# Two graph networks in one software pipeline: one hidden tile and half an aggregate move to other PSUM banks, and the normalisation's conversions are reordered

## The edit

Hidden tile 5 of each stage goes to the first aggregate bank psG[0]; the other seven rotate over the three psH banks. The second half of the second network's aggregate goes to psG[1] instead of psT. The second layer's first matmuls wait for one residual half at a time. VectorE normalises at the end of step 2 instead of in step 3. In windows of phases 0 and 1 (not `crowded`), ScalarE forms the high half before the fourth gelu instead of after it, and VectorE forms the low half ahead of the fourth `glo` instead of ahead of the fifth; in phase 2 these keep their places. The normalisation `norm(rr)` moves from step 4 to step 5 on ScalarE, and GpSimd starts the first product of the residual ahead of the inverse deviation. `LAG2 = 2` names the distance that the kernel before has too. The second network's dot products get scratch of their own (`lrl`, `lv`) instead of `nhl`. The cut diff:

```diff
 GB = 4
 HB = 3
+MG = 5
+LAG2 = 2
 SLOTS = 4
...
         return (k % PER) // SLOTS
-    def hid(k, m):
-        return (k * MF + m) % HB
+    def turn(it, k, m):
+        return (it * PER + k) * (MF - 1) + m - (m > MG)
+    def before(it, k, m):
+        n, i = divmod(turn(it, k, m) - HB, MF - 1)
+        return n * MF + i + (i >= MG) + 1
...
         psG = [bank(f"psG{i}") for i in range(2)]
         psT = bank("psT")
+        def hid(it, k, m):
+            return psG[0] if m == MG else psH[turn(it, k, m) % HB]
...
             def ffn1(it, k, m):
+                bank = hid(it, k, m)
                 l, h = layer(k), k % 2
                 if m == 0:
                     pe.wait_ge(hth_in, stage(it, k, 16, 16))
                     pe.wait_ge(htl_in, stage(it, k, 16, 16))
                     if isinstance(it, int) and it == 0 and k % SLOTS == 0:
                         pe.wait_ge(w_ok, 2 * l + 2)
-                if m >= HB or has(it, k - 1):
-                    pe.wait_ge(g_ok, stage(it, k, MF, m + 1 - HB))
+                if m == MG:
+                    if has(it, k + 1):
+                        pe.wait_ge(n_ok, stage(it, k + 1, 1, 1))
+                elif before(it, k, m) > 0:
+                    pe.wait_ge(g_ok, before(it, k, m))
                 n = 0
                 for c in range(KD):
                     for w, t in ((w1h, hth), (w1h, htl), (w1l, hth)):
-                        last = pe.matmul(psH[hid(k, m)][:], w[:, l, c, m * P:(m + 1) * P], t[h][:, c, :],
+                        last = pe.matmul(bank[:], w[:, l, c, m * P:(m + 1) * P], t[h][:, c, :],
                                          start=(n == 0), stop=(n == 3 * KD - 1))
...
                 l = layer(k)
-                if c == 0 and has(it, k - 1):
-                    pe.wait_ge(r_ok, stage(it, k - 1, 2, 2))
                 pe.wait_ge(g_ok, stage(it, k, MF, c + 1))
                 for b in range(GB):
+                    if c == 0 and b % 2 == 0 and has(it, k - 1):
+                        pe.wait_ge(r_ok, stage(it, k - 1, 2, 1 + b // 2))
                     for n, (g, w) in enumerate(((ghi, w2h), (ghi, w2l), (glo, w2h))):
...
                         if layer(k + 1) > 0:
                             pe.wait_ge(x_ok, stage(it, k - 3, 2, 2))
+                        if phase == 1 and has_group(it, q - 1):
+                            pe.wait_ge(l_low, group(it, q - 1, 2, 2))
+                            pe.wait_ge(l_high, group(it, q - 1, 2, 2))
                         aggregate(pts, xs[(k + 1) % SLOTS], agg_ps)
-                    if step < 2 and has(it, k - 1):
-                        ffn2(it, k - 1, MF - 2 + step)
+                    if step < LAG2 and has(it, k - 1):
+                        ffn2(it, k - 1, MF - LAG2 + step)
                     if step == 1 and has(it, k + 2):
...
                                 pe.wait_ge(max_ok, stage(it, k + 2, 1, 1))
                             pe.wait_ge(l_pt_ok, group(it, q - 1, 1, 1))
-                        else:
-                            pe.wait_ge(l_low, group(it, q - 1, 2, 1))
-                            pe.wait_ge(l_high, group(it, q - 1, 2, 1))
+                        elif has(it, k + 1):
+                            pe.wait_ge(n_ok, stage(it, k + 1, 1, 1))
                         for b in (2 * half, 2 * half + 1):
-                            last = pe.matmul(psT[:, b % 2 * D:(b % 2 + 1) * D], lpts[:, b, :], hl[:, b, :],
-                                             start=True, stop=True)
+                            last = pe.matmul((psT, psG[1])[half][:, b % 2 * D:(b % 2 + 1) * D], lpts[:, b, :],
+                                             hl[:, b, :], start=True, stop=True)
                         last.then_inc(l_agg, 1)
                     if step == 7 and has(it, k + 2):
                         pe.wait_ge(probs, stage(it, k + 2, 1, 1))
                         if phase == 0 and has_group(it, q - 1):
-                            pe.wait_ge(l_low, group(it, q - 1, 2, 2))
-                            pe.wait_ge(l_high, group(it, q - 1, 2, 2))
+                            pe.wait_ge(l_low, group(it, q - 1, 2, 1))
+                            pe.wait_ge(l_high, group(it, q - 1, 2, 1))
                         turn_probs(e1, pt_ps)
-                    if step >= 2 and has(it, k):
-                        ffn2(it, k, step - 2)
+                    if step >= LAG2 and has(it, k):
+                        ffn2(it, k, step - LAG2)
...
             def gelu(it, k, m):
                 act.wait_ge(ffn1_ps, stage(it, k, MF, m + 1))
-                for dst in (ghi[:, m, :], psH[hid(k, m)][:]):
-                    last = act.activation(dst, psH[hid(k, m)][:], ACT.Gelu, bias=b1col[:, layer(k), m:m + 1],
+                bank = hid(it, k, m)
+                for dst in (ghi[:, m, :], bank[:]):
+                    last = act.activation(dst, bank[:], ACT.Gelu, bias=b1col[:, layer(k), m:m + 1],
                                           scale=1.0 / WSCALE)
                 last.then_inc(gelu_ok, 1)
+            def high_part(it, k):
+                if has(it, k):
+                    act.wait_ge(n_ok, stage(it, k, 1, 1))
+                    act.activation(nhl[:, 0].rearrange("p c b d -> p b c d"),
+                                   yb[:].rearrange("p b (c d) -> p b c d", d=P), ACT.Copy).then_inc(n_hi, 1)
             def window(it, k):
                 q, phase = l1_of(k)
                 l1 = has_group(it, q)
                 if isinstance(it, int) and it == 0 and k == 0:
                     act.wait_ge(b1_ok, L)
+                crowded = l1 and phase == 2
                 for step in range(MF):
+                    if step == 3 and not crowded:
+                        high_part(it, k + 1)
                     if has(it, k):
                         gelu(it, k, step)
+                    if step == 3 and crowded:
+                        high_part(it, k + 1)
                     if step == 0 and phase == 0 and has_group(it, q - 1):
...
                         act.wait_ge(l_low, group(it, q - 1, 2, 2))
                         act.activation(ea[:], ea[:], ACT.Exp).then_inc(l_ea, 1)
-                    if step == 3 and has(it, k + 1):
-                        act.wait_ge(n_ok, stage(it, k + 1, 1, 1))
-                        act.activation(nhl[:, 0].rearrange("p c b d -> p b c d"),
-                                       yb[:].rearrange("p b (c d) -> p b c d", d=P), ACT.Copy).then_inc(n_hi, 1)
-                    if step == 4 and has(it, k - 1):
+                    if step == 5 and has(it, k - 1):
                         act.wait_ge(ln2_small, stage(it, k - 1, 4, 4))
...
                                              op0=ALU.mult, op1=ALU.add).then_inc(r_ok, 1)
+            def low_part(it, k):
+                if has(it, k):
+                    dve.wait_ge(n_hi, stage(it, k, 1, 1))
+                    dve.tensor_tensor(nhl[:, 1].rearrange("p c b d -> p b c d"),
+                                      yb[:].rearrange("p b (c d) -> p b c d", d=P),
+                                      nhl[:, 0].rearrange("p c b d -> p b c d"), ALU.subtract).then_inc(n_lo, 1)
             def residual_stats(it, k):
...
                         dve.wait_ge(kink_ok, stage(it, k + 2, 1, 1))
                         scores_and_max(rl, vv, nmax).then_inc(max_ok, 1)
-                    if step == 3 and has(it, k - 1):
-                        residual_stats(it, k - 1)
-                    if step == 3 and l1 and phase == 1:
-                        second_half(it, k, q, 1)
-                        dve.wait_ge(adj1_in, group(it, q, 16, 16))
-                        dve.tensor_scalar(mask1[:], adj1[:], 0.0, None, ALU.is_equal).then_inc(mask1_ok, 1)
-                    if step == 3 and has(it, k + 1):
+                    if step == 2 and has(it, k + 1):
                         if has(it, k):
...
                                                      mv1[:, b, 0:1], ln1[:, 1, b:b + 1], ALU.subtract, ALU.mult)
                         last.then_inc(n_ok, 1)
-                    if step == 4 and has(it, k + 1):
-                        dve.wait_ge(n_hi, stage(it, k + 1, 1, 1))
-                        dve.tensor_tensor(nhl[:, 1].rearrange("p c b d -> p b c d"),
-                                          yb[:].rearrange("p b (c d) -> p b c d", d=P),
-                                          nhl[:, 0].rearrange("p c b d -> p b c d"), ALU.subtract).then_inc(n_lo, 1)
+                    if step == 3 and has(it, k - 1):
+                        residual_stats(it, k - 1)
+                    if step == 3 and not crowded:
+                        low_part(it, k + 1)
+                    if step == 4 and crowded:
+                        low_part(it, k + 1)
+                    if step == 3 and l1 and phase == 1:
+                        second_half(it, k, q, 1)
+                        dve.wait_ge(adj1_in, group(it, q, 16, 16))
```

(26 more changed lines are left out.)

## The computation

```python
h = maximum(layernorm(x), 0)                       # x: (128, 128, 256) f32, adj: (128, 128, 128) int32
for l in range(3):                                 # first network
    s = leaky_relu(si[:, :, None] + sj[:, None, :] + attn_b[l], 0.2)   # si, sj = h @ attn_w halves
    h1 = layernorm(h + softmax(where(adj | eye, s, -inf)) @ h) * g1 + beta1
    ff = gelu(h1 @ W1[l] + b1[l]) @ W2[l] + b2[l]  # W1: 256x1024, W2: 1024x256
    h = layernorm(h1 + ff) * g2 + beta2
x = x + h
h = maximum(layernorm(x), 0)                       # second network
e = leaky_relu((h @ W.T) @ a1 + ((h @ W.T) @ a2).T, 0.2)
x = x + elu(softmax(where(adj == 0, -1e9, e)) @ h)
```

## Where the time went without the edit

| | |
|---|---|
| time, median of 3 | 2684.05 us (2683.79 to 2684.99) |
| the profiled execution | 2683.37 us, span 2681.2 us |
| TensorE matmuls busy | 2440.3 us, 91% |
| VectorE busy | 2129.0 us, 79% |
| ScalarE busy | 2038.1 us, 76% |
| GpSimd busy | 1677.6 us, 63% |
| mean granted TensorE clock | 0.978 |

### Its profile

One profiled execution on the slowest core, in us unless ns is written; L12 is line 12 of the kernel. 1 busy time (PEld: TensorE's weight loads), 2 busy tenths in 40 slices (PEclk: granted clock), 3 DMA queues, 4 the chain that ended last, 5 costly groups with the idle time before them and its releaser, 6 DMA issues.

```text
span 2681.2 us, 48311 instructions
## 1 busy us (share of the span) xinstructions
PE 2440.3 (91%) x16104; PEld 1693.3 (63%) x16104; DVE 2129.0 (79%) x7192; ACT 2038.1 (76%) x4202; POOL 1677.6 (63%) x1617
## 2 busy tenths in 40 slices
PE   2799999999999999999999999999999999999962
PEld 2576666666666666666666666666666666666641
DVE  3777898878888888888888788888888889877753
ACT  2577878778787888778787788878887888878753
POOL 2365766657765676667765577656775677656662
PEclk9899999999999999999999999999999999999985
DMA  5111221123211232112211222112321122111110
GB/s 171 32 24 25 64 64 29 25 52 75 52 36 26 43 84 44 30 35 70 65 36 25 52 68 60 29 28 48 79 48 28 37 64 64 35 34 44 44 36 32
DMA packets 299273, 129.89 MB, mean 48 GB/s; under 512 B 210960, under 2 KB 297744, under 8 KB 299024
## 3 DMA queue, kind: packets, MB, share of 16 engines
q1 hardware_dynamic: 299024, 126.81, 20.3%
HBM read 59.66 MB, written 16.78 MB: 29 GB/s over the span
## 4 chain that ended last, share of the span: by engine, by line
PE 56%; ACT 24%; DVE 15%; issue 2%; POOL 1%; DMA 1%; SPq 1%; POOLq 0%; DVEq 0%; ACTq 0%
PE psY L455 22%; PE psH L441 21%; PE psG L424 5%; DVE nhl L790 5%; ACT e L565 4%; ACT ghi L572 4%; ACT L572 3%; ACT L565 3%; DVE nhl L668 3%; ACT psH L572 3%; ACT nhl L616 2%; DVE glo L684 2%; PE psT L411 2%; PE psT L511 2%; PE psT L418 2%
## 5 line engine op out<-in xcount | busy, mean ns | idle before, releaser
L455 PE MATMUL psY<-w2h,ghi 128*128 128x256 f16 x3072 | 839.5, 273 | 98.7 <-DVE glo L684 85.1
L455 PE MATMUL psY<-w2h,glo 128*128 128x256 f16 x3072 | 838.3, 273 | 0.0
L455 PE MATMUL psY<-w2l,ghi 128*128 128x256 f16 x3072 | 838.2, 273 | 0.0
L572 ACT ACTIVATE ghi<-psH,b1col 128x512 f16<-128x512 f32 x768 | 529.3, 689 | 391.6 <-PE psH L441 380.7
L684 DVE TENSOR_TENSOR glo<-psH,ghi 128x512 f16<-128x512 f32 x768 | 525.3, 685 | 278.6 <-ACT psH L572 274.6
L441 PE MATMUL psH<-hth,w1h 128*128 128x512 f16 x1536 | 583.4, 380 | 5.8 <-DMA htl<-nhl 5.8
L441 PE MATMUL psH<-htl,w1h 128*128 128x512 f16 x1536 | 583.3, 380 | 0.0
L441 PE MATMUL psH<-hth,w1l 128*128 128x512 f16 x1536 | 583.0, 380 | 0.0
L572 ACT ACTIVATE psH<-psH,b1col 128x512 f32<-128x512 f32 x768 | 507.8, 661 | 0.0
L455 PEld LDWEIGHTS psY<-w2h,ghi 128*128 128x128 f16 x3072 | 300.5, 98 | 239.7 <-DVE glo L684 146.1
L455 PEld LDWEIGHTS psY<-w2l,ghi 128*128 128x128 f16 x3072 | 301.0, 98 | 89.7
(11 more groups left out here) (93 smaller groups left out, 4441.3 us busy)
## 6 DMA issues: line engine op xcount, KB each, us to landing
xin<-in_x_dram SPq DMA_DIRECT2D x32, 512.0 KB, 3.8
x<-in_x_dram SPq DMA_DIRECT2D x32, 512.0 KB, 5.0
out_dram<-ob SPq DMA_DIRECT2D x32, 512.0 KB, 2.9
adjin<-in_adj_dram SPq DMA_DIRECT2D x32, 256.0 KB, 3.9
adj<-in_adj_dram SPq DMA_DIRECT2D x32, 256.0 KB, 3.3
glo<-in_L_gnn_W_dram SPq DMA_DIRECT2D x3, 1024.0 KB, 4.9
ghi<-in_L_gnn_W_dram SPq DMA_DIRECT2D x3, 1024.0 KB, 5.1
hth<-nhl SPq DMA_TRANSPOSE x96, 3.0
```

Of the source, the lines that this page charges most:

```text
L455: last = pe.matmul(psY[b // 2][:, b % 2 * D:(b % 2 + 1) * D], g[:, c, b * P:(b + 1) * P], w[:, l, c, :], start=(c == 0 and n == 0 and b % ...
L572: last = act.activation(dst, psH[hid(k, m)][:], ACT.Gelu, bias=b1col[:, layer(k), m:m + 1], scale=1.0 / WSCALE)
```

## On the chip

Run time went up by 4.2%.

| | before | after |
|---|---|---|
| time, median | 2684.52 us (4 runs) | 2796.09 us (4 runs) |
| ratio to before | | 1.0416, 95% interval 1.0398 to 1.0434 |
| span of the profiled execution | 2681.2 us | 2793.1 us |
| TensorE matmuls busy | 2440.3 us | 2473.3 us |
| mean granted TensorE clock | 0.978 | 0.948 |

What follows compares the result with a forecast made beforehand. TensorE was taken as the bound: up to 67 us of added waiting, less 20 us of gains and some stall absorbed by sooner later gelus, gave about +20 us, so 2704 us, between 2655 and 2740.

Steps and rivals of the forecast that it cites:

- Which engine sets the pace: Steady part: TensorE does, idle about 4 us per three windows, mostly waiting for gelu low parts, 85.1 us over the run.
- the sixth bank removes no wait of its own: Second layer's wait at one step already asks for the low part the hidden bank needs at the next step.
- Where the loss lies: Window with the last network's dot products: later fourth low part adds up to 2.1 us per group, 67 us over 32.
- The dependence on ScalarE: Same window: VectorE idles about 1 us more, as ScalarE's high part must follow the exponential of 1.04 us.
- The length of VectorE's stretch: Same window: 8.7 us of work plus about 1 us idle, fourth low part ending about 1324.4 where 1322.27 was measured.
- The price of a wait: Dot-product window: up to 2.1 us of added TensorE waiting per group, counted as 67 us over 32 groups.
- The gains: Residual-half wait (13.0 us, perhaps half) and last network's second aggregate half's wait (8.2 us) shrink: at most some 20 us.
- The net of 20 us: Whole kernel: up to 67 us added, 20 us off, some stall absorbed by sooner later gelus; about +20 us expected.
- later gelus come sooner: Some of the added stall is absorbed because later gelus come sooner; no separate size given.

## Review

### Why the direction was right and the size and the range were wrong

The main cause: in the window with the second network's dot products (phase 1), VectorE now makes the fourth low part of the gelu output too late, mostly because one of its dot products is locked out while a GpSimd instruction of 2.45 us runs and takes 2.55 us instead of 0.42, and TensorE, which waits for that low part, comes back at half clock. With the change whole the kernel took 2796.1 us, against 2684.5 before. With nothing added but a wait that holds this one GpSimd instruction until the dot products are done, it took 2710.9 us: 85 of the 112 us.

**Which engine sets the pace, and that the sixth bank removes no wait of its own: borne out as far as runs reach.** The prediction had TensorE as the bound and the wait for the gelu's low part as most of its idle time. That wait went from 85.1 to 171.2 us and accounts for 86 of the 112 us. No run took the sixth bank alone, so that term was read from the code and isn't shown.

**Where the loss lies: right.** The prediction placed it in phase 1, where the low half of the normalised tile now precedes the fourth `glo`, and this part is no luck: with the lockout taken away the kernel was still 26 us slower than before. With the new order kept in phase 0 alone the kernel took 2685.2 us, so phase 1 carries all 111 us. The dependence on ScalarE was right too: VectorE waited 0.72 us for the high half there, where about 1 us had been forecast.

**The length of VectorE's stretch: the step that failed.** The prediction summed durations from the trace before: statistics, four dot products and a mask 3.54 us, low half 1.91 us, in all 8.7 us plus 1 us of idling, and a delay of 2.1 us. Those durations hold only beside the neighbours they had. The dot products had run while GpSimd did nothing large; moved behind the low half they meet GpSimd's second product for the residual. In the kernel before, the third dot product and GpSimd at that time:

```profile
1318.03 0.41 DVE L668 CUSTOM_DVE_ANT_0 nhl<-hl,uu 128x256 bf16<-128x256 f32 x1
```

```profile
1314.85 2.35 POOL L925 TENSOR_TENSOR ob<-ob,x 128x1024 f32<-128x1024 f32 x1
1317.64 0.23 POOL L869 TENSOR_SCALAR ln<-mv 128x4 f32<-128x4 f32 x1 [0.44 <-DVE mv L662]
1317.95 1.23 POOL L871 TENSOR_TENSOR ln<-ln,mhalf 128x4 f32<-128x4 f32 x1
```

In the kernel after, in the window read in detail:

```profile
1373.90 2.55 DVE L697 CUSTOM_DVE_ANT_0 lv<-hl,uu 128x256 bf16<-128x256 f32 x1
```

```profile
1373.71 2.45 POOL L978 TENSOR_TENSOR rb<-rb,rows 128x1024 f32<-128x1024 f32 x1
```

There the third dot product took 2.55 us, one of the four did so in 25 of the 32 groups, and the mean over all 128 second-half dot products was 0.839 us, against 0.418 us with the GpSimd instruction held, which is 54 us in total. TensorE's wait came to 5.43 us in this window, against 0.71 before and 3.27 with the lockout removed; in most phase 1 windows it came to 4.12 us, against 0.70 and 1.95. So 3.4 us were added per group where 2.1 had been forecast. Of these the lockout is 2.2; the other 1.2 is less than the forecast, since the low half took 1.23 us in its new place and not 1.91. Summed over phase 1, TensorE's waits for a low part grew from 23 to 118 us, and to 65 us with the GpSimd instruction held, where the prediction had 67 us added. With the reordering alone on the old kernel, where GpSimd's three large products fell on this stretch, three VectorE instructions took 2.55 us each, TensorE waited 8.39 us, and the kernel took 2899.7 us.

By the Trainium skill, SBUF — State Buffer, Who interferes with whom, VectorE and GpSimd share a pair of SBUF ports under an exclusive lock: a VectorE instruction with two SBUF inputs and a GpSimd instruction that reads SBUF exclude each other, and the one that comes second waits out the whole of the other. These traces agree: a dot product, with `hl` and `uu` both in SBUF, took 2.55 us beside a GpSimd instruction of 2.45 us and ended behind it, while `glo`, with one input in PSUM, took 0.68 us beside one of 2.35 us (in the kernel with the GpSimd instruction held). The low half was slowed beside GpSimd's products already before the change: 1.91 us in the window that the prediction used, 2.60 us in another, 1.23 us in its new place, clear of them.

**The price of a wait: a term that was missing.** The prediction put a microsecond of TensorE's waiting at a microsecond. After a wait of 5.43 us the granted clock was 0.50 for the next 3.6 us, the lower level of 1.2 GHz, and matmuls of 256 columns started every 0.21 us instead of 0.11; over the run TensorE was busy 33 us longer. When the stretch was filled with 18 useless matmuls, the time fell from 2796.1 to 2746.2 us, so the clock is worth about 50 us. This is no addition to the 85 us of the lockout but in part the same: with the lockout gone the waits for `glo` are 55 us shorter (171.2 to 116.4), TensorE is busy 22 us less (2473.3 to 2451.1) and the clock falls less (mean 0.971 against 0.948). The Trainium skill, TensorE: Matmul & The Clock Gate, What's actually happening, says of the array that "the default state is throttled, and activity releases the throttle"; that filling alone brought the clock back, from 0.50 to 1.00 behind the wait, agrees.

**The gains: too high, and part of another sort.** Up to 20 us were expected from waiting for one residual half at a time and from the aggregate's own bank. The waits did shrink (13.0 to 10.8 us, and 8.2 us gone from the list), but with both conversions put back and all else of the change kept the kernel took 2712.1 us, 28 us more than before: the wait for `glo` was 123.7 us there. The new order does gain, 27 us, but in phase 0. Together they cancel at 2685.2 us. Which of the remaining edits costs the 28 us wasn't tried. The traces point at GpSimd's earlier product for the residual: the low half took 2.15 us on average before the change, 2.59 us with both conversions put back and 1.89 us with the new order in phase 0 alone. That is not shown by a run of its own.

**The net of 20 us: near what remains without the lockout, but not by its terms.** With the GpSimd instruction held the kernel is 26 us slower than before, and 26 us slower than with the new order in phase 0 alone (2710.9 - 2685.2). That is what the order costs in phase 1 without the lockout, part of it probably by ScalarE's later gelu and the clock, which no run separates here. The net forecast of 20 us was near this by luck: 67 us of loss less 20 us of gains leave 47, and the other 27 were taken off, without a row, because later gelus come sooner. The gains came to nothing in the sum, the loss without the lockout was 42 us of waiting and not 67, and the waits for a fifth low part that vanished in phase 1 had been 4 us.

### What to carry to other kernels

When an instruction is moved on VectorE, look at what GpSimd will be doing beside it, and count a whole GpSimd instruction for each VectorE instruction with two SBUF inputs that meets one. A product on GpSimd that is off the critical path can be held by a semaphore until VectorE's urgent work is done; here that alone was worth 85 us. And price a long TensorE wait above its length: behind waits of 4.1 to 5.4 us the matmuls here ran at half clock, and behind waits near 2 us they did in some windows and not in others.

### What the runs showed of the hardware that was not expected

- A mask (`TENSOR_SCALAR`, int32 to bf16, one SBUF input) was held up as well: 2.55 us beside a GpSimd instruction of 2.52 us, against 0.42 us free.
- The lockout works both ways: in the kernel before, GpSimd's second product for the residual took 3.21 us from 1323.46 us on, while VectorE's low half ran until 1324.46 us (1322.55 + 1.91), against 2.35 us free.
- Useless work on the bounding engine made the kernel faster, 2746.2 against 2796.1 us, because it filled a wait that otherwise cost the clock.
